# The bound on the expert weights: a sum of absolute values on ScalarE in place of a maximum on VectorE

## What was changed

VectorE's maximum of absolute values is replaced by a pass of ScalarE with the function Abs, whose running sum along the row goes to the same element of `wmx`. The absolute values themselves are written to `w16`, which is not in use before step 8. The sum of 512 absolute values is at least as large as each of them. It stands at the end of ScalarE's unit.

```diff
-        def weights(u, i, mode):
-
-            if mode != "max":
-                return
-            k, c = divmod(u, NG)
-            wait(dve, f"ld_wst{k}", 16 * (i + 2))
-            ins = dve.tensor_reduce(wmx[:, k, c, bass.ds(i + 1, 1)], wst[k][:, c * QW:(c + 1) * QW], AX.X, ALU.max,
-                                    apply_absolute_value=True)
-            if c == NG - 1:
-                ins.then_inc(sem(f"wmax{k}"), 1)
...
-                weights(u, i, mode)
...
+        def bounds(u, i, mode):
+
+            if mode != "max":
+                return
+            k, c = divmod(u, NG)
+            wait(act, f"ld_wst{k}", 16 * (i + 2))
+            scratch = w16[k][:, :, :].rearrange("p a n -> p (a n)").bitcast(F32)
+            ins = act.activation(scratch[:, c * QW:(c + 1) * QW], wst[k][:, c * QW:(c + 1) * QW], ACT.Abs,
+                                 accum_out=wmx[:, k, c, bass.ds(i + 1, 1)])
+            if c == NG - 1:
+                ins.then_inc(sem(f"wmax{k}"), 1)
...
+                bounds(u, i, mode)
```

## The computation

```python
x = layernorm(x + attn(x))                      # 16 heads, alibi
x = layernorm(x + xattn(ctx, ctx, x, mask))     # 16 heads
probs = softmax(x_flat @ gate_w.T)
topk_probs, topk_idx = top_k(probs, 2)
hidden = relu(einsum('th,ehf->tef', x_flat, w1) + b1)   # w1: 8 x 256 x 1024
all_out = einsum('tef,efh->teh', hidden, w2) + b2       # w2: 8 x 1024 x 256
y = sum(gathered(all_out, topk_idx) * topk_probs)
x = layernorm(x + y)
```

## Where the time went without the edit

| | before |
|---|---|
| median of 3 runs | 1538.94 us (1536.47 to 1545.39) |
| span of the profiled execution | 1523.9 us |
| TensorE busy | 1115.2 us, 73% |
| VectorE busy | 1019.4 us, 67% |
| ScalarE busy | 565.9 us, 37% |
| GpSimd busy | 485.7 us, 32% |

### Its profile

One profiled execution on the slowest core, in us unless ns is written; L12 is line 12 of the kernel. 1 busy time (PEld: TensorE's weight loads), 2 busy tenths in 40 slices (PEclk: granted clock), 3 DMA queues, 4 the chain that ended last, 5 costly groups with the idle time before them and its releaser, 6 DMA issues. The chain is left out here.

```text
span 1523.9 us, 32669 instructions
## 1 busy us (share of the span) xinstructions
PE 1115.2 (73%) x9874; PEld 789.3 (52%) x9875; DVE 1019.4 (67%) x2407; ACT 565.9 (37%) x1022; POOL 485.7 (32%) x600
## 2 busy tenths in 40 slices
PE   2767888888888888888887510025999999999980
PEld 1435555555555555555555300024777777777760
DVE  2557788878777888888885340013777777777763
ACT  1324454444545565656544200001232233232224
POOL 2133343333323342434412027701222222322224
PEclk7779999999899999999988655557999999999995
DMA  8298666776487668776682132373222222222227
GB/s 212 81 229 196 145 181 161 177 166 124 114 208 210 154 181 229 207 184 160 201 223 90 45 117 105 107 277 132 44 42 44 42 43 44 42 42 44 42 32 228
DMA packets 160379, 202.15 MB, mean 133 GB/s; under 512 B 30444, under 2 KB 141692, under 8 KB 157067
## 3 DMA queue, kind: packets, MB, share of 16 engines
q1 hardware_dynamic: 147016, 183.45, 45.3%
q0 software_dynamic: 13296, 17.83, 7.1%
HBM read 122.63 MB, written 74.41 MB: 129 GB/s over the span
## 5 line engine op out<-in xcount | busy, mean ns | idle before, releaser
L1148 PE MATMUL HB<-xhi,W 128*128 128x128 f16 x2272 | 293.5, 223 | 20.3 <-issue 15.4
L1148 PEld LDWEIGHTS HB<-xhi,W 128*128 x2272 | 203.4, 99 | 63.7 <-issue 46.6
L1148 PE MATMUL HB<-xlo,W 128*128 128x128 f16 x1136 | 226.9, 222 | 0.0
L641 DVE TENSOR_REDUCE mneg<-SA 128x4 f32<-128x1024 f32 x128 | 156.6, 1223 | 88.8 <-PE SA L501 87.6
L1431 POOL DMA_INDIRECT d_sums<-ysc,tok x71 | 111.0, 1563 | 322.4 <-DMA XB<-d_rows 192.7
L869 ACT ACTIVATE PT<-SB 128x1024 f32<-128x1024 f32 x128 | 131.0, 1023 | 123.5 <-PE SB L549 122.4
L501 PE MATMUL SA<-k_stack,q_stack 99*128 99x256 bf16 x512 | 86.5, 296 | 83.7 <-DMA k_stack<-d_k 62.0
L1148 PEld LDWEIGHTS HB<-xlo,W 128*128 x1136 | 112.9, 99 | 49.9
L1341 DVE SCALAR_TENSOR_TENSOR hlo<-HB,hhi 128x512 f16<-128x512 f32 x142 | 98.3, 692 | 54.8 <-ACT hhi L1209 50.9
L1130 PE MATMUL XTp<-ident,XB 128*128 128x128 f32 x142 | 29.8, 292 | 134.7 <-DMA XB<-d_rows 134.7
L1209 ACT ACTIVATE hhi<-HB 128x512 f16<-128x512 f32 x142 | 84.2, 593 | 118.7 <-DVE HB L1333 118.7
(11 more groups left out here) (192 smaller groups left out, 2663.7 us busy)
## 6 DMA issues: line engine op xcount, KB each, us to landing
wst<-in_w SPq DMA_DIRECT2D x32, 1024.0 KB, 10.8
d_w<-w SPq DMA_DIRECT2D x16, 1024.0 KB, 8.5
W<-d_w SPq DMA_DIRECT2D x8, 2048.0 KB, 7.8
k_stack<-d_k SPq DMA_DIRECT2D x96, 128.0 KB, 7.1
XB<-d_rows SPq DMA_DIRECT2D x71, 130.0 KB, 2.1
d_rows<-fill SPq DMA_DIRECT2D x4, 1950.0 KB, 16.7
d_q<-q_part SPq DMA_DIRECT2D x16, 384.0 KB, 5.8
d_k<-k_part SPq DMA_DIRECT2D x16, 384.0 KB, 3.1
```

The costliest lines, as they stand in the source:

```text
L641: dve.tensor_reduce(mneg[:, :, 2 * half:2 * half + 2].rearrange("p t j -> p j t"), SA[:, :, :].rearrange("p j (t n) -> p j t n", n=L), AX. ...
L1148: mm = pe.matmul(out, w.rearrange("p e n -> p (e n)"), x[n % 2][:, k, :], start=(k == 0 and half == 0 and x is xhi), stop=(k == KT - 1 and ...
```

## A guess before measuring

TensorE was taken to set the attention stage's pace, VectorE close behind. From 1538.9 us, 6 gained on VectorE and 2 lost on ScalarE gave 1535, range 1525 to 1548; faster by over 0.5% 0.27, within 0.5% 0.55, slower 0.18.

## Measured

New time over old: 1.0053, so slower.

The changed kernel took 1546.34 us (median of 20 runs, 1538.26 to 1558.45) against 1540.38 us before (20 runs, 1528.63 to 1552.56). The ratio is 1.0053 with a 95% interval of 1.0028 to 1.0077: slower by 4 to 12 us. The profiled execution of the changed kernel has a span of 1540.8 us, 16.9 us above that of before; more than half of that is the spread of single executions, and only what the medians show is explained here.

The account below looks back on a forecast made before the run.

Parts of the forecast that it names:

- the gain of 6 us on VectorE: Attention stage, some 350 us: moving 64 reductions, 44 us, off VectorE shortens TensorE's waits for it by 6 us.
- TensorE sets the pace, and most of each reduction lies where VectorE would wait anyway: Attention stage, 240 to 300 us: TensorE busy 51.51 of 60 us, VectorE 51.35; reductions of 0.69 us mostly overlap waits for scores.
- Two fifths of TensorE's waits for VectorE: Attention stage: TensorE's waits for VectorE, 6.8 us in 160, make 15 over 350; the reductions' part is two fifths, 6 us.
- ScalarE's passes take 45 us and mostly fall in its idle time; 2 us lost: Attention stage: 64 passes over 128x512 mostly fit ScalarE's waits before exponentials; 2 us lost for copies TensorE waits for.
- The strongest rival: All 64 units: sums ahead of bank-releasing evictions and exponentials delay TensorE 0.25 us each, no VectorE gain, 1555 us; slower 0.18.
- the 0.7 that was forecast for a pair: Each ScalarE sum: 0.59 us, as an eviction of that size, and the readout make an estimated 0.7 us, 45 in all.

## Review

### Why the prediction was wrong

The main cause of the loss is a wait in the first 25 us. The sum stands at the end of ScalarE's unit, and in the first step it waits for the first expert weights, which land at about 25 us. ScalarE stood 13.2 us there with the eviction of the first keys behind it; that eviction ran at 28.07 us instead of 13.12, and the first scores started at 45.96 us instead of 40.56. With the first step's eight bounds given back to VectorE and the other 56 left on ScalarE the kernel took 0.9986 of the time before (0.9960 to 1.0012); with all 64 on ScalarE and the first eight right behind that eviction, 1.0008 (0.9989 to 1.0027), where the change itself, on the same chip, took 1.0035 (1.0019 to 1.0052). That order was also timed on another chip, with 1.0027 (1.0003 to 1.0051) and the first scores at 42.05 us. There it was 6.7 us above the kernel with the first eight on VectorE, a difference that stays unexplained. So the wait ahead of the eviction is the main part of the loss, some 3 to 5 us of it by the ratios, and a smaller part may be the first eight sums' in another way.

The forecast was 1535 us, a gain of 4 us on 1538.9; measured were 1546.34 against 1540.38 us, a ratio of 1.0053. The time is inside the stated range of 1525 to 1548, on the other side of no change. Two steps failed: the gain of 6 us on VectorE, which was nothing, and the wait in the first step, for which the sum had no term. Step by step:

- **TensorE sets the pace, and most of each reduction lies where VectorE would wait anyway.** This held, and more than it was believed. VectorE's busy time fell by 40.1 us, and in 240 to 400 us, where it had 19.5 us less work, its wait for the scores grew from 16.6 to 28.7 us and that for the transposed maxima from 1.7 to 5.4.
- **Two fifths of TensorE's waits for VectorE are the reductions' doing, 6 us gained.** This term failed: no gain was measured. In 240 to 400 us TensorE's waits for the maxima stayed at 2.7 us, and for the extra rows at 4.3 against 4.1. With VectorE's reductions cut to 8 columns and nothing put on ScalarE, 29.4 us less work in that group, the time was 1.0018 of before (0.9996 to 1.0040). The share of two fifths was put without a reason. In VectorE's program the operations that release TensorE's transposes come ahead of the reduction, and what comes behind it, the next maximum and the copy of the transposed maxima, waits for TensorE in any case. The 2.7 us that remain are for the maximum itself: the next scores go into the tile that it reads (SA).
- **ScalarE's passes take 45 us and mostly fall in its idle time; 2 us lost.** They added 38.3 us to its busy time. The part that falls in idle time was right: in 240 to 400 us ScalarE's wait before the exponentials went from 24.3 to 17.3 us, and TensorE waited 1.7 us for them against 2.3. Whether the seven later steps lose a microsecond or two in all is within the spread: with those sums and a repaired head 0.9986, 1.0008 and 1.0027 were measured, the last above before by its interval.
- **The strongest rival, 0.25 us lost in each of 64 units, 1555 us.** It did not come: the main loss came in one unit, once. It had a sum standing ahead of an eviction, as in what came, but the delay it priced was the pass's own length in every unit. What cost time was the wait for the weights ahead of one pass, 13.2 us, once.
- **What was left out, and decided the sign.** The forecast was taken from the steady steps alone, and the first step has no term in the sum. Two rows of the trace before would have given it: VectorE's first reduction started at 24.19 us after 4.60 us of waiting for the expert weights, and ScalarE evicted the keys at 13.12 us. A sum put ahead of that eviction must hold it back until past 24 us.

The Trainium skill's page "ScalarE: Activation LUTs", section "Table sets: the hidden batching unit", says that abs is in every table set, so that it costs no switch beside exp. The trace agrees: one table load of 1283 ns in the whole execution, before and after. The same page of the Trainium skill, section "What ACT_TABLE_LOAD costs", gives 186 ns + 0.833 ns an element for an activation with immediate scale and bias, an estimate of 612 ns for 512 elements. The trace agrees: the passes have a median of 622 ns.

### What to carry to other kernels

When work with a wait moves from one engine to another, look at what its wait now stands in front of, and look first at the step in which the pipeline fills: there the data it waits for is late, while the work behind it may be what everything else waits for. Work on an engine that is nearly as busy as the pacing one is not yet on its path; read whether it stands between a release and the pacing engine, and if not, expect the engine's own waits to grow by what it gives up. If the bounds are to be on ScalarE, the first step's belong behind the eviction of the keys, and even then no gain was measured (1.0008 and 1.0027 of before).

### What the runs showed of the hardware

An activation with a running sum appears as two instructions, the pass and a readout. The readout mostly overlaps its neighbours. From the changed kernel's timeline:

```profile
26.84 0.61 ACT L880 ACTIVATE w<-wst 128x512 f32<-128x512 f32 x1
27.36 0.18 ACT L880 ACTIVATION_READ_ACCUMULATOR w<-wst 128x1 f32 x1
27.46 0.61 ACT L880 ACTIVATE w<-wst 128x512 f32<-128x512 f32 x1
```

A pass takes 0.61 us and the readout 0.18, but the next pass starts 0.62 us after the last. From the start of a pass to the end of its readout it is 0.70 us, the 0.7 that was forecast for a pair. ScalarE's busy time rose by only 38.3 us, 0.60 for each of the 64 pairs, as they overlap their neighbours.

The long wait had a second price: the values' product, eight matmuls, took 1.99 us at 14.02 us before the change and 3.78 us at 28.93 after it. It delayed nothing that the profile shows, as TensorE then stood 13.24 us until the keys' load for the first scores. In the stretches of 13.9 to 16.1 and 28.9 to 32.8 us, the busy time of these matmuls alone (count), that of their weight loads, the granted clock, DMA share and GB/s are, before:

```profile
13.90:16.10 2.20, 1.99 (x8) 1.44 (x8) 1.00 1.05 127
```

and in the changed kernel:

```profile
28.90:32.80 3.90, 3.78 (x8) 2.52 (x8) 0.50 0.00 1
```

The granted clock was 1.00 (2.4 GHz) with TensorE idle for only 0.93 us before, and 0.50 (1.2 GHz) after 15.47 us of idleness.
